# Attention 0: the mask inside VectorE's maximum and in a GpSimd multiplication, in place of TensorE products

## The edit

For attention 0 the products of the mask with the identity go. The maximum is taken by two VectorE operations a head (one for each 128 queries), each of which adds the mask to the scores and reduces by maximum in one instruction. The exponentials are made of unmasked scores; GpSimd then multiplies each head's 512 columns, seen as int32, by a table of ones and zeros, in place. `values` waits for GpSimd, not for ScalarE, and its three groups in a batch stand later in TensorE's order. GpSimd issues the packed keys' copies between the multiplications. Four semaphores of small loads are made one.

```diff
-                if L in SOFTMAX_KEYS:
+                if L == 0:
+                    pack_batch(1)
+                    pool.wait_ge(s["mask_ready"], 1)
+                    for b in range(B):
+                        for h in range(H):
+                            pool.wait_ge(s["exp_done"], 16 * b + h + 1)
+                            held = pT[h % 8][:].bitcast(I32)
+                            pool.tensor_tensor(held, held, keep_kq[:], ALU.mult).then_inc(s["mask_done"], 1)
+                            if h == GROUP - 1 and exists(b + 2):
+                                pack_batch(b + 2)
+                elif L in SOFTMAX_KEYS:
                     for b in range(1, B):
                         pack_batch(b)
...
                         mm = pe.matmul(A[2 + h % 2][:, t], Qpack[j][0:MASK_ROW + 1, h, t * P:(t + 1) * P],
-                                       Kpack[j][0:MASK_ROW + 1, h], start=True, stop=L != 0)
-                        if L == 0:
-                            mm = pe.matmul(A[2 + h % 2][:, t], ident_bf[:], mask_bf[:, 0, t], start=False, stop=True)
+                                       Kpack[j][0:MASK_ROW + 1, h], start=True, stop=True)
...
                         mm = pe.matmul(A[h % ring][:, t], Kpack[par][0:rows, h, t * P:(t + 1) * P],
-                                       Qpack[par][0:rows, h], start=True, stop=L != 0)
-                        if L == 0:
-                            mm = pe.matmul(A[h % ring][:, t], ident_bf[:], mask_bf[:, 1, t], start=False, stop=True)
+                                       Qpack[par][0:rows, h], start=True, stop=True)
...
-                        pe.wait_ge(s["exp_done"], 16 * (8 * s_order[L] + b) + GROUP * (c + 1))
+                        if L == 0:
+                            pe.wait_ge(s["mask_done"], 16 * b + GROUP * (c + 1))
+                        else:
+                            pe.wait_ge(s["exp_done"], 16 * (8 * s_order[L] + b) + GROUP * (c + 1))
...
-                        if h == 5:
+                        if h == 5 and L != 0:
                             values(b, par, 0)
-                            if before:
-                                output(b - 1)
+                        if h == 5 and before:
+                            output(b - 1)
+                        if h == 7 and L == 0:
+                            values(b, par, 0)
                         if h == 7 and nearer:
                             proj_v(b + 1, (b + 1) % CTX_RING)
-                    values(b, par, 1)
+                    if L != 0:
+                        values(b, par, 1)
                     score(10)
...
                     score(11)
+                    if L == 0:
+                        values(b, par, 1)
                     score(12)
...
                     score(13)
-                    values(b, par, 2)
+                    if L != 0:
+                        values(b, par, 2)
                     score(14)
                     score(15)
+                    if L == 0:
+                        values(b, par, 2)
...
-                    dve.tensor_reduce(mx[:, :, h], A[2 + h % 2][:], AX.X, ALU.max).then_inc(s["smax_done"], 1)
+                    if L != 0:
+                        dve.tensor_reduce(mx[:, :, h], A[2 + h % 2][:], AX.X, ALU.max).then_inc(s["smax_done"], 1)
+                        return
+                    if b == 0 and h == 0:
+                        dve.wait_ge(s["mask_ready"], 1)
+                    for t in range(ST):
+                        e = dve.tensor_tensor_reduce(masked[:, h % 2, t], A[2 + h % 2][:, t], mask_bf[:, t], 1.0, NEG_EXP,
+                                                     ALU.add, ALU.max, mx[:, t, h:h + 1])
+                    e.then_inc(s["smax_done"], 1)
```

More of the change, by code:

```diff
@@ L71 @@
 SENT0 = 16
+SMALL = {0: 48, 1: 64, 3: 80}
 QSTEPS = 6
@@ L146, in program @@
         mask_u8 = sb("mask_u8", [P, 2, ST, S], U8, att)
-        mask_bf = sb("mask_bf", [P, 2, ST, S], BF16, att)
+        mask_bf = sb("mask_bf", [P, ST, S], BF16, att)
+        keep_kq = sb("keep_kq", [P, ST, S], I32, att)
+        masked = sb("masked", [P, 2, ST, S], BF16, att)
         pad_u8 = sb("pad_u8", [B, S], U8, att)
@@ L296, in program @@
                  "k_r1 q_mid k_mid q_split k_split pack0 pack1 pack2 pack_k0 pack_k1 pack_k2 v_copied v_ready smax_ps smax_done mT_ps m_hi m_lo mrow "
-                 "st_ps exp_done av_done o_out oT_ps on_rden on_norm o2_ps on_ready y_ps x_res mask_loaded mask_ready pad_out "
+                 "st_ps exp_done mask_done av_done o_out oT_ps on_rden on_norm o2_ps on_ready y_ps x_res mask_loaded mask_ready pad_out "
                  "nmax_ready rsum_ready vs_ready p1_ps p1_max m1_step m1_ready p2_ps exp1_done sum1_step norm1 av1_done x_ffn "
@@ L301, in program @@
                  "experts_w0 experts_w1 experts_w2 experts_w3 experts_w4 experts_w5 experts_w6 experts_w7 "
-                 "f0_router f0_step f0_hot f0_list f0_idstep f0_idx "
+                 "f_small f0_step f0_hot f0_list f0_idstep f0_idx "
                  "f0_xt f0_xgT f0_up f0_mid f0_down f0_yg f0_scatter "
-                 "f1_rhs f1_rmax f1_rall f1_rstep f1_qrhs f1_qstep f1_ps f1_y f1_acc "
+                 "f1_rmax f1_rall f1_rstep f1_qrhs f1_qstep f1_ps f1_y f1_acc "
                  "f2_w f2_h1 f2_h2 f2_w3 f2_low f2_low_ps f2_wide f2_xstep f2_xpart f2_step f2_part f2_up f2_sil f2_hA f2_mm f2_act f2_yps f2_y f2_acc "
-                 "f3_router f3_place f3_gates f3_loaded f3_hot f3_list f3_idx "
+                 "f3_place f3_gates f3_loaded f3_hot f3_list f3_idx "
                  "gather0 gather1 gather2 gather3 f3_xt f3_xgT f3_up f3_w1_act f3_w1_dve f3_mid f3_down f3_yg f3_scatter").split()
@@ L537, in ffn @@
                 if L == 0:
-                    sp.dma_start(wr0[:], a["wr0"]).then_inc(s["f0_router"], 16)
-                    sp.dma_start(br0[:], a["br0"].partition_broadcast(P)).then_inc(s["f0_router"], 16)
-                    sp.dma_start(bu0[:], a["bu0"]).then_inc(s["f0_router"], 16)
+                    sp.dma_start(wr0[:], a["wr0"]).then_inc(s["f_small"], 16)
+                    sp.dma_start(br0[:], a["br0"].partition_broadcast(P)).then_inc(s["f_small"], 16)
+                    sp.dma_start(bu0[:], a["bu0"]).then_inc(s["f_small"], 16)
                     send_rows(n)
@@ L548, in ffn @@
                 elif L == 1:
-                    sp.dma_start(rhs1[:], a["rhs1"]).then_inc(s["f1_rhs"], 16)
+                    sp.dma_start(rhs1[:], a["rhs1"]).then_inc(s["f_small"], 16)
                 elif L == 2:
@@ L558, in ffn @@
                 else:
-                    sp.dma_start(wr3[:], a["wr3"]).then_inc(s["f3_router"], 16)
+                    sp.dma_start(wr3[:], a["wr3"]).then_inc(s["f_small"], 16)
                     send_rows(n)
@@ L754, in layernorm @@
                     if pair == 1:
-                        pe.wait_ge(s[f"f{L}_router"], 48 if L == 0 else 16)
+                        pe.wait_ge(s["f_small"], SMALL[L])
                     if pair > 1:
@@ L972, in attention @@
                 proj_q(1)
-                if L == 0:
-                    pe.wait_ge(s["mask_ready"], 1)
                 if keys:
@@ L1638, in rhs_max @@
             def rhs_max():
-                dve.wait_ge(s["f1_rhs"], 16)
+                dve.wait_ge(s["f_small"], SMALL[1])
                 dve.tensor_reduce(rmax[:], rhs1[:].rearrange("p c n -> p n c"), AX.X, ALU.max, apply_absolute_value=True).then_inc(s["f1_rmax"], 1)
@@ L1755, in constants @@
                         dve.wait_ge(s["mask_loaded"], 32)
-                        dve.tensor_scalar(mask_bf[:, 0], mask_u8[:, 0], NEG_MAX, None, ALU.mult)
-                        dve.tensor_scalar(mask_bf[:, 1], mask_u8[:, 1], NEG_EXP, None, ALU.mult).then_inc(s["mask_ready"], 1)
+                        dve.tensor_scalar(mask_bf[:], mask_u8[:, 0], NEG_MAX, None, ALU.mult)
+                        dve.tensor_scalar(keep_kq[:], mask_u8[:, 1], -1.0, 1.0, ALU.mult, ALU.add).then_inc(s["mask_ready"], 1)
                     for par in range(2):
@@ L2015, in softmax_rows @@
                 if L == 0:
-                    dve.wait_ge(s["f0_router"], 48)
+                    dve.wait_ge(s["f_small"], SMALL[0])
                     link(5 * r + 1, r, dve.tensor_tensor(route[2][:], logits, bc_exp(br0[:]), ALU.add))
```

## The computation

```python
def _L0_xattn_ref(query, key, value, mask, Wq, Wk, Wv, Wo):
    Q = _split_heads(query @ Wq.T)
    K = _split_heads(key @ Wk.T)
    V = _split_heads(value @ Wv.T)
    scores = jnp.einsum('bhqd,bhkd->bhqk', Q, K) / jnp.sqrt(jnp.float32(D_K))
    scores = jnp.where(mask, -jnp.inf, scores)
    attn_w = jax.nn.softmax(scores, axis=-1)
    out = jnp.einsum('bhqk,bhkd->bhqd', attn_w, V)
    ...
    return out @ Wo.T
```

## Where the time went without the edit

| | before |
|---|---|
| time, median of 3 runs | 2252.73 us (2249.45 to 2254.94) |
| span of the profiled execution | 2247.7 us |
| TensorE products busy, whole span | 1703.3 us (76%) |
| VectorE / ScalarE / GpSimd busy, whole span | 1210.3 / 801.4 / 242.0 us |
| stretch 165 to 190 us (attention 0): TensorE / VectorE / ScalarE / GpSimd busy | 23.86 / 13.25 / 13.88 / 3.14 us of 25 |
| stretch 1100 to 1230 us (attention 2 and what follows it): TensorE / VectorE / ScalarE / GpSimd busy | 105.60 / 68.86 / 69.62 / 9.43 us of 130 |

### One profiled run, no edit

One profiled execution on the slowest core, in us unless ns is written; L12 is line 12 of the kernel. 1 busy time (PEld: TensorE's weight loads), 2 busy tenths in 40 slices (PEclk: granted clock), 3 DMA queues, 4 the chain that ended last, 5 costly groups with the idle time before them and its releaser, 6 DMA issues.

```text
span 2247.7 us, 30671 instructions
## 1 busy us (share of the span) xinstructions
PE 1703.3 (76%) x10791; PEld 1281.8 (57%) x10792; DVE 1210.3 (54%) x2181; ACT 801.4 (36%) x1752; POOL 242.0 (11%) x234
## 2 busy tenths in 40 slices
PE   2799971894776676248887999899867775599998
PEld 1577750673543444134554577777744444499997
DVE  2555527316999988866664444434366663522221
ACT  1355430223433333124554522212167762122221
POOL 0111000431000000012110000000010000233332
PEclk9999975896887788667999999999979876699999
DMA  8744241127212230035550500000065525432221
GB/s 279 100 67 63 30 166 83 38 34 141 38 33 33 40 48 2 5 72 79 73 68 3 208 2 1 2 1 2 4 109 74 70 37 192 169 71 35 35 37 29
DMA packets 91949, 144.65 MB, mean 64 GB/s; under 512 B 13803, under 2 KB 80883, under 8 KB 88435
## 3 DMA queue, kind: packets, MB, share of 16 engines
q1 hardware_dynamic: 76450, 115.44, 23.6%
q0 software_dynamic: 15360, 27.28, 7.7%
HBM read 75.63 MB, written 27.79 MB: 46 GB/s over the span
## 4 chain that ended last, share of the span: by engine, by line
PE 58%; DVE 22%; issue 7%; ACT 5%; DMA 5%; SPq 2%; DVEq 0%; POOL 0%; ACTq 0%; POOLq 0%
PE ps L1212 11%; PE ps L1287 6%; PE ps L862 6%; PE ps L1298 6%; PE ps L1197 3%; PE ps L916 3%; DVE mx L1818 3%; DVE hpart L1899 3%; PE ps L853 3%; DVE hsum L1904 2%; PE ps L1132 2%; PE ps L1122 2%; PE ps L825 2%; ACT pT L1418 2%; DMA bq<-in_bq 2%
## 5 line engine op out<-in xcount | busy, mean ns | idle before, releaser
L1818 DVE TENSOR_REDUCE mx<-ps 128x2 f32<-128x512 f32 x256 | 169.8, 686 | 148.1 <-PE ps L828 76.1
L1413 ACT ACTIVATE pT<-ps 128x512 f32<-128x512 f32 x256 | 146.0, 595 | 165.5 <-PE ps L856 91.4
L853 PE MATMUL ps<-Qpack,Kpack 99*128 99x256 bf16 (+1 forms) x768 | 167.5, 292 | 34.2 <-ACT pT L1418 16.6
L825 PE MATMUL ps<-Kpack,Qpack 97*128 97x256 bf16 x512 | 118.5, 292 | 48.2 <-DVE mx L1818 27.4
L1287 PEld LDWEIGHTS ps<-xgT,XNT 128*128 128x128 f32 x1280 | 150.5, 193 | 2.0
L1287 PE MATMUL ps<-xgT,XNT 128*128 128x128 f32 x1280 | 150.6, 276 | 0.0
L862 PE MATMUL ps<-pT,V 128*32 128x256 f32 x1536 | 114.9, 415 | 46.8 <-DVE V L1837 40.3
L1298 PE MATMUL ps<-w,mid 128*128 x640 | 144.6, 379 | 0.0
L1418 ACT ACTIVATE pT<-ps,nmax 128x256 f32<-128x256 f32 x256 | 118.0, 495 | 56.3 <-DVE nmax L1828 55.5
L1212 PE MATMUL ps<-partB,h 128*128 128x512 f32 x512 | 125.8, 409 | 10.2 <-issue 6.1
L853 PEld LDWEIGHTS ps<-Qpack,Kpack 99*128 99x128 bf16 (+1 forms) x768 | 72.5, 102 | 100.2 <-ACT pT L1418 29.6
(11 more groups left out here) (302 smaller groups left out, 3421.1 us busy)
## 6 DMA issues: line engine op xcount, KB each, us to landing
Qpack<-QP SPq DMA_DIRECT2D x192, 128.0 KB, 6.9
w<-in_w SPq DMA_DIRECT2D x16, 1024.0 KB, 6.8
Kpack<-KP POOLq DMA_DIRECT2D x96, 128.0 KB, 4.6
Kpack<-KP SPq DMA_DIRECT2D x96, 128.0 KB, 4.1
ctxT<-in_ctxT SPq DMA_DIRECT2D x32, 256.0 KB, 6.8
h<-h_rows SPq DMA_DIRECT2D x2, 4096.0 KB, 22.5
wd<-in_wd SPq DMA_DIRECT2D x4, 1536.0 KB, 14.9
xn_rows<-xn SPq DMA_DIRECT2D x16, 256.0 KB, 2.8
```

The source lines that it names most:

```text
L825: mm = pe.matmul(A[2 + h % 2][:, t], Qpack[j][0:MASK_ROW + 1, h, t * P:(t + 1) * P], Kpack[j][0:MASK_ROW + 1, h], start=True, stop=L != 0)
L853: mm = pe.matmul(A[h % ring][:, t], Kpack[par][0:rows, h, t * P:(t + 1) * P], Qpack[par][0:rows, h], start=True, stop=L != 0)
L1413: act.activation(pT[h % 8][:], A[h % 2][:], ACT.Exp).then_inc(s["exp_done"], 1)
L1818: dve.tensor_reduce(mx[:, :, h], A[2 + h % 2][:], AX.X, ALU.max).then_inc(s["smax_done"], 1)
```

## Forecast, written ahead of the run

TensorE was taken to set attention 0's pace, with VectorE's maxima the near next limit. Terms: 2253 + 1 (seven batches) + 5 (last batch) + 1 (first batch) = 2260 us, range 2236 to 2296 us.

## On the chip

The edit cost 1.5% of the run time.

| | before | after |
|---|---|---|
| time, median of 4 runs | 2251.09 us (2246.21 to 2254.94) | 2283.4 us (2281.82 to 2285.87) |
| ratio, 95% interval | | 1.0148 (1.0131 to 1.0164) |
| span of the profiled execution | 2247.7 us | 2284.0 us |
| table load that ends attention 0 (ScalarE) | 305.70 us | 341.18 us |
| from there to the end of the span | 1942.0 us | 1942.8 us |

The change costs 32.3 us in the medians. The last row says where: the two traces differ by 36.3 us, of which attention 0 holds 35.5 us. What follows it is the same within 0.8 us.

A forecast was written before the change was run, and what follows sets the result against it.

The forecast's parts named there:

- TensorE sets the pace, and its products' 7 us a batch will not all be gained, since VectorE's maxima lie near: Attention 0: dropping 64 mask products a batch saves 7.0 us of TensorE work, but VectorE's maxima limit the gain.
- The new maximum takes 0.85 us a head: VectorE in attention 0: two operations of 256 columns take 0.85 us a head, adding 3.8 us a batch.
- A multiplication takes 1.1 to 1.2 us, with the key copies about 22 us a batch: GpSimd in attention 0: 512 columns take 1.1, perhaps 1.2 us; key copies' issue adds 3.1 us a batch.
- GpSimd's work stays hidden in the middle batches: Attention 0: GpSimd's near 22 us a batch stays hidden in middle batches, forecast at 27.8 us each.
- +1 was forecast: Seven batches of attention 0 at 24 + 3.8 = 27.8 us gain nothing, about +1 us in all.
- The last batch costs 5 us more: Attention 0's last batch: 19.2 us of multiplications replaces about 15 us, and the last group waits one multiplication more: +5 us.
- The first batch costs 1 us more: Attention 0's first batch: its maxima cost another +1 us.
- The way to end not slower: 0.70 us a head for the maximum: Attention 0: maximum overlaps product stretches, batch takes 26 us, 11 us less, 6 us given back: about 2248 us.
- The second time given for this way, 2238 us: Same way to end not slower, if attention 0's last batch hides its multiplications too: 2238 us.

## Looking back

### Why the prediction was right in its direction and short in its size

The forecast was 2260 us, slower, within 2236 to 2296; the kernel took 2283.4 us, 32.3 us over before, where 7 to 9 us were forecast.

**Main cause.** The new multiplications on GpSimd, 16 a batch at 1.23 us, became what attention 0 waits for: they hold 52.3% of its chain of waits from 108 to 300 us. When each multiplied only half of its columns (which leaves half of the mask out), with all else as changed, the kernel took 2246.3 us in place of 2283.4 (before, on that chip: 2248.65). With only the mask inside VectorE's maximum, and no multiplication, it took 2242.25 us. With the multiplications and the old maximum it took 2271.9 us.

A lower TensorE clock went with the loss and made it larger. The granted clock was 0.84 in place of 1.00 from 115 to 290 us, with long runs at the lower of its two levels after waits for GpSimd. With the multiplications and the old maximum it was 0.97 there, and the batches in the middle took 29.4 in place of 30.3 us. The microsecond between them is TensorE's transposes and first scores at the two levels (2.15 against 1.10 us), while the stretch with the maxima takes 3.1 us in both. In the last batch the same TensorE work takes about 2 us more in front of the multiplications and 2.2 us more behind them than it took before at full clock, and in between GpSimd stands 0.8 us for an exponential that comes late behind it. The sum of these rows, 5 us of that batch's 14.7, is my estimate of what the lower clock costs there. No run changes the clock alone, so its share of the 32.3 us stays open.

**TensorE sets the pace, and its products' 7 us a batch will not all be gained, since VectorE's maxima lie near.** This held. Even with halved multiplications and no mask products, a batch took 28.4 to 30.0 us against 29.0 before. The batch before was put at 27.6 us as a mean with the short first and last ones, while the middle ones take 29.0 us. Attention 2, which has no mask products, was put at 25.8 us a batch in the same way, where its middle ones take 27.3 us. Its times do not say what paces it, but its chain of waits does bear the forecast out, as the maximum is its largest line (19.7% from 1060 to 1200 us, against 6.1% in attention 0).

**The new maximum takes 0.85 us a head.** Too dear. Two operations of 419 ns, overlapped, and two accumulator reads of 82 ns follow each other at 0.345 us, so a head takes 0.69 us against 0.60. The Trainium skill, page "VectorE: DVE Perf Modes", section "Two Vector instructions with no wait between them", says that an operation which also writes out its accumulator is two instructions, and the trace agrees: 256 maxima and 256 accumulator reads.

**A multiplication takes 1.1 to 1.2 us, with the key copies about 22 us a batch.** Near: 1.23 us each, and 23.2 us of unbroken work. From 256 columns (0.70 us apart) to 512 (1.23 us apart) a column costs (1.23 - 0.70) / 256 = 2.1 ns. The Trainium skill, page "GPSIMD Engine Reference", section "3.1 Elementwise — side-by-side cycle accounting", has about 2.6 cycles an element for an addition of two inputs. At the page's 1.2 GHz I estimate 2.2 ns an element from it, and the trace agrees.

**So GpSimd's work stays hidden in the middle batches.** This step failed. It set 22 us of busy time against 27.8 us of batch, as if GpSimd could work at any time of the batch. It cannot: its last multiplication of a batch releases values that stand in TensorE's order ahead of the next batch's scores, and 7.1 us pass until it has something to multiply. 23.2 + 7.1 = 30.3 us is the batch. Over the seven intervals from the first batch's maxima to the last's (86.35 to 299.21 us, before 84.86 to 278.40 us) the loss is 212.9 - 193.5 = 19.3 us, where +1 was forecast.

**The last batch costs 5 us more.** The sixteen multiplications did show there, but the size was too small: 42.0 in place of 27.3 us, +14.7 us. The term set 19.2 us of multiplications against 15 us and 1 us of wait. From the end of the batch before, the last batch took 26.4 in place of 17.9 us: 20.5 us of multiplications, and in front of them the same loop's stop, 5.9 us. The term also left out that GpSimd ends the batch before later (+3.9 us), and that the work behind the last multiplication takes 7.8 in place of 5.6 us, at the lower TensorE clock.

**The first batch costs 1 us more.** It cost 1.5 us by the maxima's last step (86.35 against 84.86 us), which is near.

**The way to end not slower: 0.70 us a head for the maximum.** The maximum did come out at 0.69 us, and without the multiplications the kernel gained 6 us (2242.25 against 2248.65 us). With them it could not, as GpSimd's loop set the batch. The second time given for this way, 2238 us, does not follow from the terms: 2248 us less the 5 us of the last batch is 2243 us.

The forecast thus had the right sign partly by luck. Its dearer maximum, which was to eat the gain, was given 3.8 us a batch and took 16 x (0.69 - 0.60) = 1.4 us, and the multiplications, which were to be hidden in seven of the eight batches, made the loss.

The one new order that was tried as a remedy did not work. With four scores and their exponentials moved ahead of the values that wait for GpSimd, the waits for it fell from 27.1 to 8.2 us in total, but the waits for the maxima rose from 15.8 to 30.6 us and the kernel took 2283.4 us again. Moving the key copies to another queue gave 6.8 us. In both a batch in the middle still took about 30 us or more, as other waits took the place of the one removed. Of the runs with multiplications on GpSimd, only the one that halved them brought the time back.

### What to carry to other kernels

Work moved to an idle engine is hidden only if that engine can do it at all times of the period. Follow the loop: what its last result releases, what stands behind that in the in-order queue, and how long until its next input; busy time plus that latency is the batch. Price the last iteration apart, with the backlog that the slow engine brings into it, and time the halves of a change apart: here one half gained 6 us and the other lost 23. And look at what the new waits do to TensorE's clock, since the work behind a wait can then take twice as long.

### What the runs showed of the hardware that was not expected

VectorE's operations with two inputs in SBUF took longer while GpSimd multiplied. Such an operation on 512 columns took 679 ns before. The one that makes the low part of the queries took 837 ns in the changed kernel, and in the kernel with four scores moved ahead two other subtractions took 789 and 1608 ns. VectorE's new maximum, with one input in PSUM, kept its 419 ns. GpSimd pays as well: four multiplications at the start of a batch, where such operations of VectorE run, took 5.40 us (1.35 us each, against 1.23 us in the runs of twelve), and single ones took up to 1719 ns, against 1252 ns for the fastest. The Trainium skill, page "GPSIMD Engine Reference", section "8. Key points", says that GpSimd shares its SBUF interfaces with VectorE and that instructions of VectorE with two SBUF inputs contend; the trace agrees.

An int32 multiplication on GpSimd costs what a float32 addition does: 2.1 ns a column against 8813 / 4096 = 2.15 ns.

After a wait for GpSimd TensorE was granted the lower of its two levels even while it was busy again: 0.50 from 219 to 224 us in the changed kernel, with TensorE busy for all of the 5 us, and still 0.52 up to 231.3 us. The eight products of the output projection took 3.65 us there and 1.92 us before. That batch is one of the two that took 33 us.
